# The down projection of a gated feed-forward block by seven products instead of eight

### What is the reference?

```python
def _dequant(wq, scale):
    return (wq.astype(jnp.float32) - 128.0) * scale[:, None]
Wd = _dequant(down_w, down_scale)            # [2048, 8192], integers 0..255
...
h = silu(hidden @ Wg.T) * (hidden @ Wu.T)    # [tokens, 8192]
ffn = jnp.einsum('bsi,hi->bsh', h, Wd)       # the down stage
...
x = xn_in + attention(...) + ffn
```

### What was edited?

The token rows, the inner blocks and the columns are halved, and one level of Strassen's algorithm makes the four output quarters of seven products. The stage runs over two column slices (`f`) of four groups of 16 steps. A step covers a pair of inner blocks (two tiles' halves) and holds 16 matmuls (two products) in groups 0 to 2 and 8 (one product) in group 3: 896 matmuls in a slice, 1,792 in all. For each step VectorE makes the weight operands from 1, 2 or 3 raw blocks of 128x1024 (difference of two raw blocks, where 128 cancels, or raw minus 128), and GpSimd or VectorE (`p` or `v` in `MADE`) makes sums or differences of rows of `h`, 128x2x512. Both kinds of operand have two buffers, used in turn. Raw blocks have eight buffers. Products leave PSUM by ScalarE copies and VectorE additions at the ends of groups, into twelve running sums; `finish_vector` scales a sum and adds the residual rows, which ScalarE and GpSimd now prepare.

```diff
+GROUPS = [[(0, (2, 3), (1024, 1536, "-")), (4, (3,), (0, 1024, "+"))],
+          [(0, (1, 3), (0,)), (4, (0, 1), (0, 512, "-"))],
+          [(4, (2, 0), (1536,)), (0, (0, 3), (0, 1536, "+"))],
+          [(4, (0,), (512, 1536, "+"))]]
+BLOCKS = [(2, 3), (0, 1, 3), (0, 2, 3), (0,)]
+STEPS = 128
...
+        if len(_x[2]) == 3:
+            _by_vector = _i < 2 or (_g == 0 and _j == 1) or (_g == 3 and _i % 2 == 0)
+            _row.append((_j, "v" if _by_vector else "p"))
...
+    DONE_STEP += [64 * _f + _k for _k in (36, 39, 42, 45)]
+    DONE_STEP += ([64 + _k for _k in (3, 4, 5, 6, 7, 7, 8, 8, 9, 9, 10, 10)] if _f == 0 else
+                  [64 + _k for _k in (53, 55, 57, 59)] + [128] * 8)
...
+        for n in range(8, len(RAW)):
+            if n % 2 == 0 and n // 2 - 3 < 7:
+                for i in (2 * (n // 2 - 3), 2 * (n // 2 - 3) + 1):
+                    self.load_h(e, i)
...
+            self.load_raw(e, n)
...
+    def load_raw(self, e, n):
+        i, b = RAW[n]
+        if n >= 8:
+            e.wait_ge(self.s_wd, RAW[n - 8][0] + 1)
+        e.dma_start(out=self.raw[n % 8][:, :], in_=self.d["dwp"][64 * (i // 64) + 16 * b + i % 16, :, :]
+                    ).then_inc(self.s_lr[n % 8], 16)
...
     def down_tensor(self, e):
+        for i in range(STEPS):
+            f, g, k = i // 64, i // 16 % 4, i % 16
+            e.wait_ge(self.s_wd, i + 1)
+            e.wait_ge(self.s_hv, COUNT["v"][i])
+            if COUNT["p"][i]:
+                e.wait_ge(self.s_hp, COUNT["p"][i])
...
+            for j, (first, _, rows) in enumerate(GROUPS[g]):
+                for t in range(4):
+                    if k == 0:
+                        self.free_tensor(e, f, g, j, t)
+                    for o in range(2):
+                        src = (self.hd[i % 2][j][:, o, t * 128:(t + 1) * 128] if len(rows) == 3
+                               else self.rows_of(k, rows[0] + t * 128, 128)[:, o, :])
+                        m = e.matmul(self.bank[first + t][:, :], src, self.wd[i % 2][j][:, o * 512:(o + 1) * 512],
+                                     start=(k == 0 and o == 0), stop=(k == 15 and o == 1))
...
+    def sum_rows(self, e, i, engine):
+        k = i % 16
+        for j, by in MADE[i]:
+            if by != engine:
+                continue
...
+                self.left(e, i - 2)
...
+            one, two, op = GROUPS[i // 16 % 4][j][2]
+            e.tensor_tensor(self.hd[i % 2][j][:, :, :], self.rows_of(k, one, 512), self.rows_of(k, two, 512),
+                            ALU.add if op == "+" else ALU.subtract).then_inc(self.s_hv if engine == "v" else self.s_hp, 1)
+    def weights_vector(self, e, i):
...
+            self.left(e, i - 2)
...
+            if len(parts) == 1:
+                m = e.tensor_scalar(dst[:, :], raw[0][:, :], -128.0, None, ALU.add)
+            else:
+                m = e.tensor_tensor(dst[:, :], raw[0][:, :], raw[1][:, :], ALU.subtract)
+        m.then_inc(self.s_wd, 1)
+        self.sum_rows(e, i, "v")
     def down_vector(self, e):
+        e.wait_ge(self.s_h, 64)
+        n = 0
+        for i in range(1, STEPS + 1):
+            g = i // 16 - 1
+            if i % 16 == 1 and i > 16:
+                self.add_first(e, g)
+            if i < STEPS:
+                self.weights_vector(e, i)
+            if i % 16 == 1 and i > 16:
+                self.add_rest(e, g)
+            while n < 32 and DONE_STEP[n] == i < STEPS:
+                self.finish_vector(e, n)
+                n += 1
+        self.add_first(e, 7)
+        while n < 32:
+            if n == 28:
+                self.add_rest(e, 7)
+            self.finish_vector(e, n)
+            n += 1
...
+    def finish_vector(self, e, n):
...
+        e.tensor_mul(dst[:, :], dst[:, :], self.dsc[q % 2][:, :]).then_inc(self.s_fm, 1)
+        e.wait_ge(self.s_ra, n + 1)
+        e.wait_ge(self.s_fm, n + 1)
+        e.tensor_add(dst[:, :], dst[:, :], self.xl[n % 3][:, :]).then_inc(self.s_fn, 1)
...
     def gpsimd(self, e):
...
+        for i in range(STEPS + 1):
+            if i < STEPS:
+                self.sum_rows(e, i, "p")
+            while n < 32 and (DONE_STEP[n] <= i + 3 and n < 26 or i == STEPS):
+                e.wait_ge(self.s_rx, n + 1)
+                e.wait_ge(self.s_la[n % 3], 16 * (n // 3 + 1))
+                e.tensor_add(self.xl[n % 3][:, :], self.xl[n % 3][:, :], self.accl[n % 3][:, :]).then_inc(self.s_ra, 1)
+                n += 1
```

More of the change, by code:

```diff
@@ L113 @@
                                             for _i in range(_n + 1))) for _n in range(64)]
+GROUPS = [[(0, (2, 3), (1024, 1536, "-")), (4, (3,), (0, 1024, "+"))],
[4 more added lines that the diff above has]
+STEPS = 128
+PAIRS = list(range(16)) + [30, 31] + list(range(16, 30))
+RAW = [(_i, _b) for _i in range(STEPS) for _b in BLOCKS[_i // 16 % 4]]
+RAWS = {_x: _n for _n, _x in enumerate(RAW)}
+MADE = []
+for _i in range(STEPS):
+    _g, _row = _i // 16 % 4, []
+    for _j, _x in enumerate(GROUPS[_g]):
+        if len(_x[2]) == 3:
+            _by_vector = _i < 2 or (_g == 0 and _j == 1) or (_g == 3 and _i % 2 == 0)
+            _row.append((_j, "v" if _by_vector else "p"))
+    MADE.append(_row)
+COUNT = {_e: [sum(_x[1] == _e for _row in MADE[:_i + 1] for _x in _row) for _i in range(STEPS)] for _e in "vp"}
+DONE = []
+DONE_STEP = []
+for _f in range(2):
+    DONE += [(_t, 2 * _f + 1, 4 + _t) for _t in range(4)] + [(_t, 2 * _f, _t) for _t in range(4)]
+    for _t in range(4):
+        DONE += [(4 + _t, 2 * _f, 4 + _t), (4 + _t, 2 * _f + 1, 8 + _t)]
+    DONE_STEP += [64 * _f + _k for _k in (36, 39, 42, 45)]
+    DONE_STEP += ([64 + _k for _k in (3, 4, 5, 6, 7, 7, 8, 8, 9, 9, 10, 10)] if _f == 0 else
+                  [64 + _k for _k in (53, 55, 57, 59)] + [128] * 8)
 class Program:
@@ L130, in __init__ @@
         din("ubp", [32, 128, 4096], BF16)
-        din("dwp", [32, 128, 4096], BF16)
+        din("dwp", [128, 128, 1024], BF16)
         din("cosp", [128, S], F32)
@@ L212, in __init__ @@
         self.xst = [at(f"xst{i}", [128, 512], F32, (161536, 136960)[i // 4] + 2048 * (i % 4)) for i in range(8)]
-        self.hres = [at(f"hres{i}", [128, 2048], BF16, a + 4096 * i) for i in range(16)]
+        self.hall = [at("hall0", [128, 16, 2048], BF16, a), at("hall1", [128, 2, 2048], BF16, 161536),
+                     at("hall2", [128, 14, 2048], BF16, 169728)]
+        self.hres = [self.hall[0][:, i, :] for i in range(16)]
         self.wc = [at(f"wc{i}", [128, 7168], BF16, 87808 + 14336 * i) for i in range(2)]
@@ L222, in __init__ @@
         self.sf = at("sf", [128, 512], F32, 227072)
-        self.hring = [at(f"hring{i}", [128, 2048], BF16, 161536 + 4096 * i) for i in range(2)]
+        self.hring = [self.hall[1][:, i, :] for i in range(2)]
         self.bc = [at(f"bc{i}", [128, 8, 512], BF16, 169728 + 8192 * k) for i, k in enumerate((0, 6, 2, 3, 4, 5, 1))]
@@ L227, in __init__ @@
         self.x2t = at("x2t", [128, 8, 512], BF16, 128768)
[L229 to L233, removed]
+        self.hback = [self.hall[2][:, i, :] for i in range(14)]
+        self.raw = [at(f"raw{i}", [128, 1024], BF16, 116480 + 2048 * i) for i in range(8)]
+        self.wd = [[at(f"wd{i}{j}", [128, 1024], BF16, 87808 + 4096 * i + 2048 * j) for j in range(2)] for i in range(2)]
+        self.hd = [[at(f"hd{i}{j}", [128, 2, 512], BF16, o) for j, o in enumerate(os)]
+                   for i, os in enumerate(((96000, 98048), (100096, 157440)))]
+        self.xl = [at(f"xl{i}", [128, 512], F32, 102144 + 2048 * i) for i in range(3)]
+        self.accl = [at(f"accl{i}", [128, 512], F32, 108288 + 2048 * i) for i in range(3)]
+        self.dsc = [at(f"dsc{i}", [128, 512], F32, o) for i, o in enumerate((114432, 159488))]
+        self.sums = [at(f"sums{i}", [128, 512], F32, 132864 + 2048 * i) for i in range(12)]
         self.bank = [nc.alloc_psum_tensor(f"bank{i}", [128, 512], F32) for i in range(8)]
@@ L314, in __init__ @@
         self.s_hd = [sem(f"s_hd{i}") for i in range(2)]
-        self.s_hb = sem("s_hb")
+        self.s_hb = [sem(f"s_hb{i}") for i in range(7)]
         self.s_ds = [sem(f"s_ds{i}") for i in range(2)]
[L318 to L321, removed]
+        self.s_lr = [sem(f"s_lr{i}") for i in range(8)]
+        self.s_wd = sem("s_wd")
+        self.s_hv = sem("s_hv")
+        self.s_hp = sem("s_hp")
+        self.s_sp = sem("s_sp")
+        self.s_pg = sem("s_pg")
+        self.s_ed = sem("s_ed")
+        self.s_ea = sem("s_ea")
         self.s_lx = [sem(f"s_lx{i}") for i in range(3)]
+        self.s_la = [sem(f"s_la{i}") for i in range(3)]
         self.s_rx = sem("s_rx")
-        self.s_la = [sem(f"s_la{i}") for i in range(8)]
-        self.s_st = [sem(f"s_st{i}") for i in range(8)]
+        self.s_ra = sem("s_ra")
+        self.s_fm = sem("s_fm")
+        self.s_fn = sem("s_fn")
+        self.s_st = [sem(f"s_st{i}") for i in range(12)]
         self.nv = 0
@@ L441, in sync @@
                 self.spill_h(e, (j - 5) // 2)
-        for k in range(3):
```

(211 more changed lines are left out.)

### What does the profiler show before the change?

How to read it: one execution, slowest core, us unless ns; L and a number is a source line. 1 busy time by engine, 2 the same in 40 slices (tenths; PEclk the granted TensorE clock), 3 DMA queues, 4 the chain that set the end, 5 groups by cost and what they waited for, 6 DMA issues and landing times.

```text
span 2236.0 us, 34597 instructions; the slowest of 8 cores (2226.8 to 2236.0 us)
## 1 busy us (share of the span) xinstructions
PE 2176.8 (97%) x10950; PEld 1103.2 (49%) x11160; DVE 1525.8 (68%) x1684; ACT 908.8 (41%) x1522; POOL 735.5 (33%) x516
## 2 busy tenths in 40 slices
PE   6899999999999999999999999999999989999999
PEld 4565564646465655444444444444444434444444
DVE  6758787786969686817988988988988613232322
ACT  6566666665656667314344344344344300000000
POOL 4543525344343510004445445455544500000000
PEclk9999999999999999999999999999999999999999
DMA  9842534435162536562222222233333283535351
GB/s 295 252 121 70 138 92 103 118 77 148 47 165 56 130 103 157 103 161 81 95 87 83 91 85 90 89 119 113 96 122 114 88 268 124 165 108 161 111 158 51
DMA packets 109278, 270.31 MB, mean 121 GB/s; under 512 B 27312, under 2 KB 35632, under 8 KB 94256
## 3 DMA queue, kind: packets, MB, share of 16 engines
q1 hardware_dynamic: 90672, 234.54, 36.4%
q10 hardware_dynamic: 18432, 33.56, 5.4%
HBM read 223.49 MB, written 39.85 MB: 118 GB/s over the span
## 4 chain that ended last, share of the span: by engine, by line
PE 85%; DVE 6%; DMA 3%; issue 3%; SPq 1%; ACT 1%; POOL 0%; POOLq 0%; DVEq 0%; ACTq 0%
PE bank L833 34%; PE bank L861 17%; PE bank L690 11%; PE bank L685 10%; PE bank L723 4%; PE bank L815 4%; PE bank L758 4%; DMA wr<-dwp 1%; DMA wf<-wip 1%; DVE rb L1064 1%; PE bank L769 1%; DVE tsum L1044 1%; SPq L550 1%; DVE q L983 1%; DVE sqr L992 1%
## 5 line engine op out<-in xcount | busy, mean ns | idle before, releaser
L833 PE MATMUL bank<-bc,wc 128*128 128x512 bf16 x3513 | 770.0, 379 | 3.7
L833 PEld LDWEIGHTS bank<-bc,wc 128*128 128x128 bf16 x3584 | 350.7, 98 | 422.9
L1328 ACT ACTIVATE ebig<-bank,biasc 128x512 bf16<-128x512 f32 x512 | 348.3, 687 | 250.4 <-PE bank L723 232.8
L690 PE MATMUL bank<-xn,wbf 128*128 128x512 bf16 x1503 | 376.4, 382 | 3.0 <-ACT q L1315 1.4
L685 PE MATMUL bank<-wbf,xn 128*128 128x256 bf16 x2048 | 259.0, 273 | 1.2 <-ACT k L1315 0.6
L690 PEld LDWEIGHTS bank<-xn,wbf 128*128 128x128 bf16 x1536 | 150.9, 98 | 187.3 <-issue 12.2
L1517 POOL CAST wbf<-wf 128x512 bf16<-128x512 f32 x192 | 196.5, 1046 | 140.3 <-DMA wf<-wip 118.8
L685 PEld LDWEIGHTS bank<-wbf,xn 128*128 128x128 bf16 x2048 | 200.1, 98 | 64.9 <-issue 3.4
L861 PE MATMUL bank<-wc,hres 128*128 128x512 bf16 x1003 | 220.7, 379 | 2.0 <-DVE wc L1116 0.9
L1116 DVE TENSOR_SCALAR wc<-wr 128x4096 bf16<-128x4096 bf16 x32 | 39.4, 1232 | 260.2 <-PE bank L861 225.7
L861 PE MATMUL bank<-wc,hback 128*128 128x512 bf16 x879 | 199.4, 381 | 8.3 <-DVE wc L1116 7.2
(11 more groups left out here) (105 smaller groups left out, 2443.7 us busy)
## 6 DMA issues: line engine op xcount, KB each, us to landing
wf<-wip SPq DMA_DIRECT2D x192, 256.0 KB, 4.7
wr<-gbp SPq DMA_DIRECT2D x32, 1024.0 KB, 5.7
wr<-ubp SPq DMA_DIRECT2D x32, 1024.0 KB, 6.4
wr<-dwp SPq DMA_DIRECT2D x32, 1024.0 KB, 5.7
xt<-xb SPq DMA_DIRECT2D x16, 1024.0 KB, 11.3
wf<-wop SPq DMA_DIRECT2D x64, 256.0 KB, 4.5
wobs<-wst SPq DMA_DIRECT2D x64, 128.0 KB, 3.7
wob<-wobs SPq DMA_DIRECT2D x4, 2048.0 KB, 10.3
```

What stands on the lines that cost most here:

```text
L690: m = e.matmul(self.pj[n % 2][:, :], self.wbf[0 if kind[0] == "Q" else 1][:, c * 256 + half:c * 256 + half + 128], self.xn2[t][:, c * 512: ...
L833: m = e.matmul(self.bank[n % 8][:, :], self.wc[j % 2][:, w * 1024 + c * 128:w * 1024 + (c + 1) * 128], self.bc[b][:, c, :], start=(c == 0) ...
L1328: e.activation(self.ebig[:, kb * 512:kb * 512 + 512], self.psc[n % 2][:, :], AF.Exp, bias=self.biasc[g % 2][:, hh:hh + 1], scale=SCALE).th ...
```

### How fast was the old version?

| | before |
|---|---|
| time, median of 3 (lowest to highest) | 2238.27 us (2237.03 to 2238.42) |
| profiled execution, its own time | 2237.78 us |
| its span, slowest core (all cores) | 2236.0 us (2226.8 to 2236.0) |
| TensorE matmul busy | 2176.8 us, 97% |
| VectorE, ScalarE, GpSimd busy | 1525.8, 908.8, 735.5 us |
| granted TensorE clock, all cores | 0.997 to 1.000 |
| matmuls of the down stage, two groups of line 861 | 220.7 + 199.4 us busy |
| weights of the down stage, each 1024 KB | 32 loads, 5.7 us to landing |

### Did it help?

The edit cost 7.5% of the run time.

The kernel became slower: 2405.01 us (median of 4, 2403.51 to 2406.58) against 2238.23 us; ratio 1.0746, interval 1.0728 to 1.0765. That is 167 us more; forecast were about 30 more, and at most 64.

What follows compares the result with a forecast made beforehand. The prediction took TensorE alone to bound the kernel where the change acts. With 93 us added and 63 removed, it forecast about 30 us slower, 2268 us, range 2205 to 2302.

Steps and rivals of the forecast that it cites:

- the first mechanism: Where operands are prepared: VectorE and GpSimd do not read SBUF side by side, so their times add; group 0, 4.0 us.
- GpSimd's operand sums: Preparation longer than a step's matmuls: 17 us in group 0, 7 in group 2, 14 in group 3, none in group 1.
- the finishes: 24 finishes inside the stage, 1.4 us each on GpSimd and 1.4 on VectorE; a third exposed, 22 us added.
- What is removed: On TensorE: 256 of 2,048 matmuls, 56 us, and probably a 7.2 us load wait; 63 us removed.
- the wait on loads at the start: TensorE's wait on the loads of the first quarter, 7.2 us, which would probably go.
- GpSimd and VectorE add up at SBUF: In each step's operand preparation the two engines' times add, as they do not read SBUF side by side.
- my own rule: Per step, add GpSimd's and VectorE's times and compare with 3.48 us for sixteen matmuls, 1.74 for eight.
- The tail, 13 us longer: At the end: eight additions and sixteen finishing operations, some 13 us longer than the two of before.
- The bursts of PSUM additions, 20 us: VectorE's PSUM additions, 0.69 us each, in bursts of four to eight ahead of the next weights; stalls 20 us.
- The way to the other side: GpSimd's sums short or little blocked, steps keep TensorE's pace, only bursts and tail remain: near 2210 us; chance of faster 0.30.

### Why was the prediction wrong in size and right in direction?

The direction and the first mechanism held; two terms of the sum, GpSimd's operand sums and the finishes, were far too small. The main cause of the slowdown is that the operand preparation which replaces an eighth of the matmuls does not fit into the matmuls' time: GpSimd's sums of inner rows block VectorE's work on the weights and on the finishes, and in the shortest steps they are too long themselves. In a kernel freed of two waits (residual rows added up one step ahead of a finish and not three, scale loads on another queue), leaving those sums out, and nothing else, took 69 us off (ratio 1.0186 against 1.0494 to the kernel before), and 85 us (1.0049 against 1.0431) where the loads of residual and attention rows were out as well. The second cause is an order: 51 us went with one number, how many steps ahead of a finish GpSimd adds up its residual rows. Taken away one after the other, the two waits were worth 56 of the 167 us, those loads 14 and the sums 85; 11 stayed.

1. What is removed: 256 of 2,048 matmuls and a 7.2 us wait, 63 us. From the first matmul of the stage at 1778.8 us to the last the kernel before took 452.7 us, and 1,792 matmuls at 0.2158 us are 387: 66 us. Right, but the wait on loads at the start, which I had let go, grew: the first group of 16 steps took 82.9 us for 55.2 us of matmuls, and with sums and residual loads left out it still took 81.5. VectorE waited there 9.1 us for the last inner values and 18.1 us for raw weights, whose loads one queue issues in turn with those of inner values; that this order is the reason was not tested.

2. GpSimd and VectorE add up at SBUF. This is what happened. In a steady step of the first group GpSimd's sum took 2.12 us, and VectorE's difference, issued 0.04 us later, 2.63 us, where it takes 0.70 us when there are no sums. The Trainium skill, page SBUF — State Buffer, section "SBUF: two separate sides", calls what the two engines share "an exclusive lock, not a bandwidth split"; the trace agrees, with 0.55 us from the end of GpSimd's operation to the end of VectorE's.

3. The size of that term was wrong: forecast were 38 us (17 in groups 0, 7 in groups 2, 14 in groups 3, none in groups 1). Between the traces of the two runs that differ by the sums alone, without residual loads, it is 76 us, group by group of both slices together: 22 us in groups 0, nearly all in the second slice, 8 in groups 1, 17 in groups 2 (64.8 against 56.3, 65.0 against 56.3), 28 in groups 3 (44.5 against 33.1, 52.4 against 35.6). A steady step of group 0 was priced right, 4.0 us forecast and 3.86 measured from the start of its sum to TensorE's step. Groups 1 were put at nothing, although their steps hold the same operations as those of groups 2, one sum on GpSimd and two differences on VectorE: by my own rule 3.7 us against 3.48, 7 us in all, and 8 were measured. In groups 3 a pair of steps was forecast at 4.4 us and takes 4.8, 1.35 over its matmuls. Only every second step has a GpSimd sum there, so all of them use one buffer of the two, and each begins only when TensorE has left it; in one pair looked at, 0.55 of TensorE's 1.18 us of idleness is the sum's own time and not the blocking. In the whole stage TensorE's waits for VectorE's operands fell from 79.5 to 37.1 us without the sums, and those for the sums were 13.4. The steps with finishes and those at the bursts were not priced with the blocking at all.

4. The finishes, 22 us: this step failed most. I counted their operations, 2.8 us each, and took a third as exposed, without a reason. In the trace the group of steps with 12 finishes took 154.0 us and the same group without them 82.9: 71 us more, though it is the group without them that bears the late start of the stage. What I missed is who waits for whom. GpSimd works in order and adds up residual rows three steps ahead. With two finishes per step that is up to six finishes ahead, but there are three buffers, so the addition waits for a load that begins only when VectorE has finished an earlier sum, which VectorE does after weights whose buffers TensorE must first release. TensorE meanwhile waits for GpSimd's next sum, behind that addition. The trace shows the ring, 19.7 us from one step to the next. With the look-ahead cut to one step, and every load and operation kept, the group took 108.9 us and the kernel 51 us less (ratio 1.0519 against 1.0746). The third was wrong without the ring too. With the residual loads left out as well, four steps in a row with two finishes each came 8.0 us apart, against 3.86 for a steady step without any, with VectorE busy throughout: a multiplication of 0.68 us took 2.60 beside GpSimd's sum. That makes 2.1 us a finish, an estimate from these two step times: three quarters of the 2.8.

5. The tail, 13 us longer: it was 23 us longer, 28.0 us behind the last matmul against 4.5. With only three loads of residual rows made it lasted 22, so some 6 us are waits for residual rows and the rest is VectorE's 15 to 16 us of additions and finishes, and what GpSimd puts between them.

6. The bursts of PSUM additions, 20 us, were not measured alone. With sums and residual loads left out groups 3, whose steps are the shortest beside two bursts, are still 5.4 and 8.0 us over their matmuls, and the second slice's group 0 is 16 over, with finishes and bursts together.

7. The way to the other side, steps that keep TensorE's pace because GpSimd's sums are short or blocked for little: its condition did not hold. And even with those sums and the residual loads gone the kernel took 1.0049 times the time of before: the start (26 us), groups 3 (13), the finishes' group (16) and the longer tail (18) use up the 66 us of matmuls saved.

Left open: how much the scale loads cost that stood in SyncE's queue ahead of raw weights. They held the queue for 85.2 us; moved to another queue the kernel took 7 us less, within the intervals. The residual loads were worth 14 us with GpSimd's sums and 31 us without, the first within the intervals. How much of the sums' 69 to 85 us is the blocking, and how much their own time, was not separated by a run; TensorE's waits for VectorE, which fell by 42 us without the sums against 13 for the sums themselves, say mostly the blocking.

### What carries over to other kernels?

When an algorithm saves matmuls by preparing operands on other engines, price the preparation per step: add VectorE's and GpSimd's times where both work from SBUF, and compare that with the step's matmuls; here 3.86 us stood against 3.45. Price the steps that hold other work too in the same way; here two finishes made it 8.0. Then walk the order of every engine that prepares operands and has other duties too: if such an engine runs ahead by more items than there are buffers, the producer's next operand waits for the consumer's release, and the engines take turns. Counting busy time finds the first, and only the order of waits finds the second.

### What did the runs show of the hardware that I had not expected?

The waits cost a second time, in TensorE's clock. In the group with the closed loop the granted clock was 0.72 on average, and 16 matmuls took 6.46 us in the loop's step, behind 13.2 us of idleness, where they take 3.61 in a steady step of the first slice: most of it at the lower of the two levels, 1.2 instead of 2.4 GHz. TensorE was busy 73.1 us in the group, against 55.8 for as many matmuls in a group at a granted clock of 1.00, 17 us more for the same work. With the look-ahead cut the clock there rose to 0.83.

GpSimd's sum of two half-precision inputs, 1,024 elements a partition, took 2.12 us undisturbed, hardly less than the 2.33 us of its product of two 4-byte inputs. The operations differ, but halving the bytes read bought almost nothing.
